# Attention rounds of nine steps with one unsplit step each, scores six steps ahead

## The diff under test

A round is nine steps: slot 0 is unsplit, slots 1 to 8 are split, taken in order from the heads. Each batch of 512 steps has 57 rounds, the last one of eight steps. The 57 unsplit steps of a batch are the whole last head (32) and the first 25 steps of the head before it; the last 7 steps of that head are split ones. The fold of its unsplit part adds onto the PSUM bank of its split sums. Over both batches there are 114 unsplit and 910 split steps (before: 128 and 896). VectorE's four subtractions of a round cover 2, 2, 2 and 2 steps (before: 1, 2, 2 and 2; the last round of a batch still does so). The unsplit steps have one exponential slot for each batch, apart from the ring of eight slots of the split steps. TensorE issues scores six steps ahead.

```diff
--- before.py
+++ after.py
@@ -38,8 +38,8 @@
     KT = M // P
     UNITS = B * H
     STEPS = KT // 2
-    NP = 8
-    LEAD = 5
+    NP = 9
+    LEAD = 6
     SCALE = float(DH) ** -0.5
     CONSTS = 2 + 3 + 9 + E + 3
     OC = 2 * DH + 1
@@ -47,8 +47,13 @@
     BOX = DH + H
-    SPLIT = H - H // NP
-    ROUNDS = B * H * STEPS // NP
+
+    BATCH_STEPS = H * STEPS
+    ROUNDS = -(-BATCH_STEPS // NP)
+    WHOLE_HEAD, MIXED = H - 1, H - 2
+    MIXED_FROM = ROUNDS - STEPS
+    SPLIT = H - 1
+    ALL_STEPS = B * BATCH_STEPS
     RESID_TILES = 124
     ONE, LOW = DH, DH + 1
@@ -148,8 +153,10 @@
         key_high, key_low = region(48, [PB * N_BANK], F16), region(56, [PB * N_BANK], F16)
         qparts = region(32, [UNITS, L], F16)
-        prob = region(64, [NP, 2 * N_BANK])
-        prob_lo = region(160.25, [NP, 2 * N_BANK], BF16)
+        prob = region(64, [NP - 1, 2 * N_BANK])
+        prob_lo = region(160.25, [NP - 1, 2 * N_BANK], BF16)
+
+        prob_whole = [region(139.5, [2 * N_BANK]), region(156, [2 * N_BANK])]
         v_sb = region(96, [B * KT, OC], F16)
         sums = region(112.25, [UNITS, LT, OC])
@@ -272,17 +279,32 @@
         def step_at(g):
-            r, j = divmod(g, NP)
-            b, rb = divmod(r, ROUNDS // B)
+            b, gb = divmod(g, BATCH_STEPS)
+            r, j = divmod(gb, NP)
             if j == 0:
-                w, step = divmod(rb, STEPS)
-                return b, SPLIT + w, step, b * (H - SPLIT) + w
-            h, step = divmod(rb * (NP - 1) + j - 1, STEPS)
-            return b, h, step, b * SPLIT + h
-
-        ALL_STEPS = ROUNDS * NP
-        last_step_of = {step_at(g)[:2]: g for g in range(ALL_STEPS)}
-
+                h, step = (WHOLE_HEAD, r) if r < STEPS else (MIXED, r - STEPS)
+                return b, j, h, step, None
+            h, step = divmod(r * (NP - 1) + j - 1, STEPS)
+            if h == MIXED:
+                step += MIXED_FROM
+            return b, j, h, step, b * SPLIT + h
+
+        def place_of(g):
+            b, gb = divmod(g, BATCH_STEPS)
+            j = gb % NP
+            return prob[:, j - 1] if j else prob_whole[b]
+
+        def used_by(g):
+
+            gb = g % BATCH_STEPS
+            return g - NP if g < BATCH_STEPS or gb >= NP else g - (BATCH_STEPS - (ROUNDS - 1) * NP)
+
+        last_split, last_whole = {}, {}
+        for g in range(ALL_STEPS):
+            b, j, h, _, _ = step_at(g)
+            (last_split if j else last_whole)[b, h] = g
+
+        LATE_PARTS = 1
         BOUND_AT = 2
         BOUND_BANK = (7, 3)
@@ -598,49 +620,61 @@
             def exponentials(g):
                 act.wait_ge(s["scores_ready"], g + 1)
-                act.wait_ge(s["prob_slot_free"], g + 1)
+                act.wait_ge(s["prob_slot_free"], used_by(g) + 1 + NP)
                 sl = 2 * (g % 2)
-                nc.scalar.activation(prob[:, g % NP], psum[:, sl:sl + 2, :].rearrange("p a n -> p (a n)"),
+                nc.scalar.activation(place_of(g), psum[:, sl:sl + 2, :].rearrange("p a n -> p (a n)"),
                                      ACT.Exp, scale=SCALE).then_inc(s["exp_done"], 1)
             def copy_sums(b, h):
-                act.wait_ge(s["prob_slot_free"], last_step_of[b, h] + 1 + NP)
+                if (b, h) == (0, 0):
+
+                    act.wait_ge(s["late_key_lo"], LATE_PARTS)
+                    act.wait_ge(s["keys_loaded1"], 16 * 6)
+                if (b, h) == (1, 0):
+
+                    act.wait_ge(s["qparts_loaded1"], 16 * 12)
+                    act.wait_ge(s["box_loaded1"], 32)
+                if h == MIXED:
+                    act.wait_ge(s["whole_folded"], 2 * b + 2)
+                else:
+                    act.wait_ge(s["prob_slot_free"], last_split[b, h] + 1 + NP)
                 nc.scalar.copy(sums[:, b * H + h].rearrange("p t c -> p (t c)"),
                                psum[:, 4 + (b * SPLIT + h) % 2, 0:LT * OC]).then_inc(s["out_slot_free"], 1)
             def read_whole(b, h):
-                act.wait_ge(s["prob_slot_free"], last_step_of[b, h] + 1 + NP)
-                if (b, h) == (0, SPLIT):
-
-                    act.wait_ge(s["late_key_lo"], 1)
+                act.wait_ge(s["prob_slot_free"], last_whole[b, h] + 1 + NP)
+                if (b, h) == (0, WHOLE_HEAD):
+
+                    act.wait_ge(s["late_key_lo"], LATE_PARTS)
                 nc.scalar.copy(whole_out[0:3 * DH + 1], psum[0:3 * DH + 1, 6 + h % 2, :]).then_inc(s["whole_read"], 1)
-            def copy_whole(b, h):
-
-                act.wait_ge(s["whole_folded"], b * (H - SPLIT) + h - SPLIT + 1)
-                nc.scalar.copy(sums[:, b * H + h].rearrange("p t c -> p (t c)"), psum[:, 6 + h % 2, 0:LT * OC])\
-                    .then_inc(s["whole_slot_free"], 1)
+            def copy_whole(b):
+
+                act.wait_ge(s["whole_folded"], 2 * b + 1)
+                nc.scalar.copy(sums[:, b * H + WHOLE_HEAD].rearrange("p t c -> p (t c)"),
+                               psum[:, 6 + WHOLE_HEAD % 2, 0:LT * OC]).then_inc(s["whole_slot_free"], 1)
             for g in range(ALL_STEPS):
                 exponentials(g)
-                for (b, h), last in last_step_of.items():
-                    if h < SPLIT and g == last + NP:
-                        if (b, h) == (1, 0):
-
-                            act.wait_ge(s["qparts_loaded1"], 16 * 12)
-                            act.wait_ge(s["box_loaded1"], 32)
-                        copy_sums(b, h)
-                    if h >= SPLIT and g == min(last + NP, ALL_STEPS - 1):
-                        read_whole(b, h)
-                    if h >= SPLIT and g == last + 2 * NP:
-                        copy_whole(b, h)
+                for b in range(B):
+                    for h in range(MIXED):
+                        if g == last_split[b, h] + NP:
+                            copy_sums(b, h)
+                    if g == last_whole[b, WHOLE_HEAD] + NP:
+                        read_whole(b, WHOLE_HEAD)
+                    if g == last_whole[b, WHOLE_HEAD] + 2 * NP:
+                        copy_whole(b)
+                    if g == min(last_whole[b, MIXED] + NP, ALL_STEPS - 1):
+                        read_whole(b, MIXED)
+                    if g == last_whole[b, MIXED] + 2 * NP:
+                        copy_sums(b, MIXED)
             act.wait_ge(s["wc_loaded"], 16)
             nc.scalar.copy(wc_hi, wc_sb).then_inc(s["wc_high"], 1)
-            copy_whole(B - 1, H - 1)
-            copy_sums(B - 1, SPLIT - 1)
+            copy_sums(B - 1, MIXED - 1)
+            copy_sums(B - 1, MIXED)
             for i in range(TT):
                 act.wait_ge(s["concat_tp"], i + 1)
@@ -1002,14 +1036,20 @@
-            with dve.Fori(0, ROUNDS) as i:
-                for first, size in ((1, 1), (2, 2), (4, 2), (6, 2)):
-
-                    dve.wait_ge(s["exp_done"], i * NP + (first + size + 2))
-                    both = prob[:, first:first + size].rearrange("p a n -> p (a n)")
+            def low_parts(before, groups):
+
+                for first, size in groups:
+
+                    dve.wait_ge(s["exp_done"], before + (first + size + 2))
+                    both = prob[:, first - 1:first - 1 + size].rearrange("p a n -> p (a n)")
                     hi = both.bitcast(BF16).rearrange("p (n two) -> p n two", two=2)[:, :, 1]
-                    nc.vector.tensor_tensor(prob_lo[:, first:first + size].rearrange("p a n -> p (a n)"), both, hi, ALU.subtract)\
-                        .then_inc(s["lo_ready"], 1)
+                    nc.vector.tensor_tensor(prob_lo[:, first - 1:first - 1 + size].rearrange("p a n -> p (a n)"), both, hi,
+                                            ALU.subtract).then_inc(s["lo_ready"], 1)
+
+            for b in range(B):
+                with dve.Fori(0, ROUNDS - 1) as i:
+                    low_parts(i * NP + b * BATCH_STEPS, ((1, 2), (3, 2), (5, 2), (7, 2)))
+                low_parts(b * BATCH_STEPS + (ROUNDS - 1) * NP, ((1, 1), (2, 2), (4, 2), (6, 2)))
             dve.wait_ge(s["wc_high"], 1)
             low_part(wc_lo, wc_sb, wc_hi).then_inc(s["wc_split"], 1)
             def split_heads(t):
@@ -1412,12 +1452,10 @@
             pe.sem_inc(s["prob_slot_free"], NP)
             pe.sem_inc(s["out_slot_free"], 2)
-            pe.sem_inc(s["whole_slot_free"], 2)
-
             def scores(g):
                 pe.wait_ge(s["exp_done"], g + 1)
-                b, h, step, _ = step_at(g)
+                b, _, h, step, _ = step_at(g)
                 if g == 1:
                     pe.wait_ge(s["v_copied"], B * PB)
@@ -1432,9 +1470,11 @@
             def values_whole(g):
-                b, h, step, n = step_at(g)
+                b, _, h, step, _ = step_at(g)
                 if step == 0:
-                    pe.wait_ge(s["whole_slot_free"], n + 1)
+                    if b:
+                        pe.wait_ge(s["whole_slot_free"], b)
+                        pe.wait_ge(s["whole_read"], 2 * b)
```

(42 more changed lines are left out.)

## The computation

```python
c = concatenate([ctx, ctx], axis=1)            # the context twice
qh = (layernorm(x) @ w_q) -> 2 x 16 heads x 512 x 32
k, v = split(c @ w_kv)                         # 32 columns each, one set for all heads
attn_prob = softmax(qh @ k.T / sqrt(32))       # 8192 different keys
out = (attn_prob @ v) over all heads, @ w_concat
```

## Baseline

| what | value |
|---|---|
| time, median of 3 runs | 1558.75 us (1557.09 to 1559.3) |
| profiled execution: its own time | 1558.29 us |
| its span | 1556.5 us |
| PE busy | 1494.0 us (96%) |
| DVE (VectorE) busy | 1347.2 us (87%) |
| ACT (ScalarE) busy | 1137.4 us (73%) |
| mean granted TensorE clock | 0.982 of full |
| PE share of the chain that ended last | 90%: scores 29%, split values 28%, unsplit values 8% |

### One profiled run, no edit

How to read it: one execution, slowest core, us unless ns; L and a number is a source line. 1 busy time by engine, 2 the same in 40 slices (tenths; PEclk the granted TensorE clock), 3 DMA queues, 4 the chain that set the end, 5 groups by cost and what they waited for, 6 DMA issues and landing times.

```text
span 1556.5 us, 43438 instructions
## 1 busy us (share of the span) xinstructions
PE 1494.0 (96%) x19272; PEld 989.5 (64%) x19272; DVE 1347.2 (87%) x1158; ACT 1137.4 (73%) x1345; POOL 35.9 (2%) x42
## 2 busy tenths in 40 slices
PE   8999599999999999999999999999999889988998
PEld 6666256666666666666666666666666578766786
DVE  3857799999999999999999999999999977675666
ACT  3436489999999999999999999999999641052111
POOL 1100500000000000000000000000000000000000
PEclk9999899999999999999999999999999899999999
DMA  9738040000000000000000000000000130410001
GB/s 357 268 112 251 19 118 2 2 2 2 2 2 2 2 2 2 2 2 2 2 2 2 2 2 2 2 2 2 2 2 2 56 122 0 118 46 1 0 1 54
DMA packets 38904, 61.42 MB, mean 39 GB/s; under 512 B 3331, under 2 KB 14659, under 8 KB 38467
## 3 DMA queue, kind: packets, MB, share of 16 engines
q1 hardware_dynamic: 38724, 58.71, 11.6%
HBM read 51.27 MB, written 2.10 MB: 34 GB/s over the span
## 4 chain that ended last, share of the span: by engine, by line
PE 90%; DVE 6%; issue 2%; ACT 2%; DMA 1%; SPq 0%; PEldq 0%; DVEq 0%; PEld 0%; ACTq 0%
PE psum L1429 29%; PE psum L1473 28%; PE psum L1227 13%; PE psum L1445 8%; PE psum L1268 3%; PE psum L1255 3%; PE psum L1611 1%; DVE late_parts L766 1%; PE psum L1612 1%; PE psum L1613 1%; ACT arena L603 1%; DVE arena L755 1%; DMA resid<-in_x_dram 0%; DMA arena<-in_ctx_dram 0%; DVE context_parts L766 0%
## 5 line engine op out<-in xcount | busy, mean ns | idle before, releaser
L1011 DVE TENSOR_TENSOR arena<-arena 128x2048 bf16<-128x2048 f32 (+1 forms) x512 | 1006.3, 2025 | 36.2 <-ACT arena L603 33.3
L603 ACT ACTIVATE arena<-psum 128x1024 f32<-128x1024 f32 x1024 | 965.2, 1028 | 75.0 <-PE psum L1429 74.4
L1473 PEld LDWEIGHTS psum<-arena 128*128 128x128 bf16 x14336 | 549.1, 98 | 226.9 <-DVE arena L1011 41.3
L1429 PE MATMUL psum<-arena 98*128 98x512 f16 x2048 | 614.3, 381 | 15.0 <-PEq L1411 12.6
L1473 PE MATMUL psum<-arena 128*128 128x65 f16 x14336 | 584.9, 193 | 1.4 <-DVE arena L1011 1.4
L1429 PEld LDWEIGHTS psum<-arena 98*128 98x128 f16 x2048 | 130.9, 98 | 128.9 <-ACT arena L603 112.9
L1227 PE MATMUL psum<-late_parts 128*128 128x512 f32 x864 | 204.7, 394 | 3.9 <-DVE late_parts L766 3.2
L1227 PEld LDWEIGHTS psum<-late_parts 128*128 128x128 f32 x864 | 162.3, 189 | 38.8 <-DVE late_parts L766 2.5
L1445 PE MATMUL psum<-arena,resid 128*33 128x512 f32 x496 | 131.4, 608 | 0.0
L783 DVE COPY arena<-psum 128x1024 f32<-128x1024 f32 x32 | 39.0, 1222 | 60.8 <-PE psum L1255 60.7
L717 ACT ACTIVATE arena<-psum 128x512 f32<-128x512 f32 x16 | 9.5, 598 | 96.9 <-PE psum L1227 96.9
(11 more groups left out here) (179 smaller groups left out, 674.9 us busy)
## 6 DMA issues: line engine op xcount, KB each, us to landing
arena<-in_ctx_dram SPq DMA_DIRECT2D x32, 1024.0 KB, 7.7
arena<-in_L_attn_w_qkv_dram SPq DMA_DIRECT2D x3, 1024.0 KB, 7.4
resid<-in_x_dram SPq DMA_DIRECT2D x4, 512.0 KB, 9.5
arena<-arena SPq DMA_DIRECT2D x8, 256.0 KB, 4.1
resid<-in_x_dram SPq DMA_DIRECT2D x2, 1024.0 KB, 6.6
arena<-in_L_ffn_Wu_dram SPq DMA_DIRECT2D x8, 256.0 KB, 5.2
arena<-in_L_ffn_Wv_dram SPq DMA_DIRECT2D x8, 256.0 KB, 5.3
arena<-in_L_ffn_Wo_dram SPq DMA_DIRECT2D x2, 1024.0 KB, 7.9
```

Source lines behind the costliest of these rows:

```text
L603: nc.scalar.activation(prob[:, g % NP], psum[:, sl:sl + 2, :].rearrange("p a n -> p (a n)"), ACT.Exp, scale=SCALE).then_inc(s["exp_done"], 1)
L1011: nc.vector.tensor_tensor(prob_lo[:, first:first + size].rearrange("p a n -> p (a n)"), both, hi, ALU.subtract)\
L1429: last = nc.tensor.matmul(psum[:, 2 * (g % 2) + a, :], kparts[0:3 * DH + 2, first:first + P], qparts[0:3 * DH + 2, b * H + h, :], start=Tr ...
L1473: mm = nc.tensor.matmul(psum[:, 4 + n % 2, t * OC:(t + 1) * OC], lhs, v, start=step == 0 and a == 0 and t == 0 and part == 0, stop=False, ...
```

## On the chip

Change in run time: -0.53%.

The changed kernel took 1550.22 us (median of 5 runs, 1547.63 to 1552.11), against 1557.76 us before (5 runs, 1556.99 to 1559.3): a ratio of 0.9947, 95% interval 0.9932 to 0.9962. That is 7.5 us less, inside the predicted range and short of the 10.7 us forecast (1558.75 - 1548). The profiled execution took 1550.65 us.

What follows compares the result with a forecast made beforehand. The prediction saw the attention loop close to three limits at once (TensorE, VectorE, ScalarE). Rounds and copies summed to 1028 us against 1038, so 10 to 11 us less: 1548 us, range 1537 to 1558.

Steps and rivals of the forecast that it cites:

- The other half of the change: Attention loop: scores one step earlier give exponential and subtraction about 0.93 us more, so most waits at round starts go.
- TensorE's sum: TensorE's work in a new attention-loop round of nine: 1.51 + 8 x 0.925 = 8.91 us; 14 steps changed take off 8 us.
- VectorE next to no slack: Attention loop: four double subtractions at 2.20 us each make VectorE's round about 8.85 to 8.95 us, leaving next to no slack.
- The strongest way to the other side: Attention loop: VectorE pays loop overhead and waits openly, round 9.15 us or more, kernel near 1563 us; chance of slower 0.07.
- The terms above TensorE's sum: Attention loop: rounds about 8.11 us before; after, rounds at 8.96 us against TensorE's 8.91, plus about 9 us for copies.
- The sum itself: Whole attention loop: 112 rounds at 8.96 us, two at 8.0 and about 9 for copies give 1028 us against 1038.
- stages before and after the loop should stay as they are: Outside the attention loop: the stages before and after it were to keep their times, with no change.

## Looking back

### Why the prediction was right, and which terms were off

**The main cause.** TensorE paces the attention loop, and the change makes 14 of its 128 unsplit steps into split ones. An unsplit step with its scores costs TensorE 1.51 us, a split one 0.925 us, which makes 14 x 0.585 = 8.2 us. The changed kernel's rounds of nine take 8.91 us, exactly 1.51 + 8 x 0.925. With VectorE's subtraction cut in half the time of the changed kernel stays (1549.79 against 1550.22 us, and 1007.66 against 1007.67 us from the second to the last unsplit step), so it is TensorE's own work that counts, though VectorE is busy 35.52 of 35.80 us. The rest of the gain from the second to the last unsplit step is 4.1 us of waits for VectorE that went, less about 2 us that copies and folds of head sums cost more: 8.2 + 4.1 - 2.1 = 10.2 us at equal work.

**The other half of the change is a condition more than a gain.** The prediction expected scores six steps ahead to remove most of the waits for VectorE. They do, but alone, in rounds of eight, they changed nothing (1558.61 against 1557.7 us), because ScalarE then waited 2.11 us in place of 1.03 for each fold, which took back 3.2 of the 4.0 us that the rounds gained. With rounds of nine and the scores left at five steps the kernel took 1574.39 us, 24 us more than with six: rounds of 9.19 us, and 182 waits of weight loads for VectorE between 330 and 1200 us. With the subtraction halved on top, five steps sufficed (1546.98 us, rounds of 8.91). As an estimate from the rows: from the start of the scores of a pair's second step to the first weight load of the pair's values TensorE takes four steps and 0.22 us, 3.9 us in all, or, with six ahead, five steps and 0.22 us, 4.8 us. In the kernel with rounds of nine and five ahead such scores started at 604.06 us, the exponential at 604.70, and the subtraction ran from 605.76 to 608.05 us: 4.0 us. With five steps that just doesn't fit. The kernel before had the same five steps and paid only 4.1 us for such waits. Why rounds of nine pay so much more isn't shown. A likely reason is that VectorE has next to nothing left with which to catch up: back to back its subtractions started 2.21 us apart, 8.83 of the 8.91 us of a round. The prediction counted on fewer waits from this half and didn't see that without it the change would have been a loss.

**TensorE's sum: right.** 8.91 us a round was forecast and measured, and the steps kept their prices.

**VectorE next to no slack: right, and harmless.** Four double subtractions were put at 8.85 to 8.95 us a round; four rounds took VectorE 35.52 us, 8.88 each. The round was put at 8.96 us, 0.05 us above TensorE's sum, and 8.91 was measured where no copy falls.

**The strongest way to the other side did not come.** VectorE's loop overhead was feared to push the round to 9.15 us. With six steps ahead weight loads waited for VectorE once between 330 and 1230 us. With five the round became 9.19 us, and by late data, not by overhead: across the end of VectorE's loop its subtractions started 2.21 us apart (605.76 and 607.97 us), as they did inside it.

**The terms above TensorE's sum: too high on both sides, and the errors cancelled.** The prediction took 8.11 us a round before, some 15 us above TensorE's sum over the loop, and for the changed kernel 0.05 us a round and 9 us for copies, 14.6 us. From the second to the last unsplit step the rounds stood 12.6 us above TensorE's sum before and 10.7 us after. That the forecast of the difference held there (some 10 us, and 10.15 measured) is in part luck. The 10.7 us are 24 copies at 0.15 us, 3.6 us, and some 7 us at the three ends of unsplit heads inside the loop, with their folds. On the side of the kernel before, waits for VectorE cost 4.1 us (halving its subtraction took the stretch from 1018.75 to 1014.68 us). The change took that away and lost about 2 us elsewhere: a head now ends every fourth round at the same place, and all its copies show, while with the subtraction halved only 12 rounds of the kernel before showed one.

**The sum itself.** 112 x 8.96 + 2 x 8.0 + 9 is 1028.5 us, 9.6 us below the 1038 us of the kernel before. The prediction read this as 10 to 11 us and forecast 10.7, so about 1 us of its miss is in this reading.

**The step that failed: "stages before and after the loop should stay as they are".** From the last unsplit step to the end the changed kernel took 3.05 us more in the profiled pair, where the prediction put nothing, and about 1.4 of them belong to the change. After the last unsplit step the input x is loaded, and the next stage waits for it. VectorE's wait at the end of the loop, in the kernel before and then in the changed one:

```profile
1235.21 0.55 DVE L1031 RECIPROCAL arena<-arena 128x64 f32<-128x64 f32 x1 [1.20 <-DMA resid<-in_x_dram]
```

```profile
1225.96 0.55 DVE L1071 RECIPROCAL arena<-arena 128x64 f32<-128x64 f32 x1 [3.37 <-DMA resid<-in_x_dram]
```

From the start of the last unsplit step this took 1235.21 - 1225.84 = 9.37 us before and 1225.96 - 1215.19 = 10.77 us after. All three profiles with rounds of eight have 9.4 us and all four with rounds of nine 10.7 to 11.2 us, so about 1.4 us belong to the change. The two loads were issued 1.1 us after that step's start in both kernels (at 1226.93 and 1216.29 us), so it is the time from issue to landing that grew (median 7.3 us against 6.6). Why the same 2 MB land later wasn't tried and stays open. The other 1.6 us of the tail, from there to the end, can't be put down to the change: this rest took 321.3 to 322.4 us in the three profiles with rounds of eight and 320.2 to 322.9 us in the four with rounds of nine.

The start of the loop was no constant either, though the prediction put its first round at the price of all others. In the changed kernel the first scores started at 185.67 us, 5.3 us earlier than before, and yet the second unsplit step began 0.43 us later: 21.85 us from the one to the other, against 16.13 before. With rounds of nine, six steps ahead and half the subtraction, which gives TensorE the same work, it was 18.78 us. So a round of nine and a sixth step of scores, in part at the low clock, put about 2 us more there (2.7 against the kernel before, 1.7 against that kernel with half the subtraction, 17.06 us). Another 3.1 us are TensorE's first split values coming late, and more steps at the low clock, where a split step took 1.73 us (198.99 to 200.72 us) in place of 0.925. GpSimd and VectorE in the changed kernel:

```profile
187.06 7.95 POOL L488 TENSOR_TENSOR arena<-arena 128x4096 f16<-128x4096 f32 x1
```

```profile
189.93 13.83 DVE L1046 TENSOR_TENSOR arena<-arena 128x2048 bf16<-128x2048 f32 x4 [5.76 <-ACT arena L625]
...
204.99 35.63 DVE L1046 TENSOR_TENSOR arena<-arena 128x2048 bf16<-128x2048 f32 x16 [1.23 <-ACT arena L625]
```

The first four subtractions took 13.83 us, while four take 8.9 later: 4.9 us more, and GpSimd's instruction ended 5.1 us after the first of them had started. That first one took 7.23 us in place of 2.28 and ended 2.2 us after GpSimd's. The Trainium skill, page SBUF — State Buffer, section "SBUF: two separate sides", says that a VectorE instruction with two SBUF inputs and a GpSimd one that reads SBUF take a shared pair of ports in turn, each for its whole length; these rows agree with it. TensorE waited for the first of them:

```profile
197.30 1.04 PE L1516 MATMUL psum<-arena 128*128 128x65 f16 x16 [0.81 <-DVE arena L1046]
```

So the early start of the scores was lost here: the split values waited for the subtraction, and that for GpSimd. How much of this is in every run is open. Over all profiles the second unsplit step began at 206.97 to 208.43 us with rounds of eight and at 205.98 to 208.57 with rounds of nine. The head start was in this profile and in no other (188.76 to 190.96 us in the others), as VectorE's instruction before the loop took 5.14 us here and 7.8 to 8.6 in the others.

### What to carry to other kernels

Count an engine's time per round step by step from the timeline before changing the mix of steps: the sum for the engine that paces (here 1.51 + 8 x 0.925) gave the new round to 0.01 us, while another engine at 99% cost nothing. An engine without slack may still be unable to make up for a late start. Where an edit takes its slack, look whether the producer must run further ahead in the same edit; here either half alone was worth nothing or cost 16.7 us. Look also at what is tied to a fixed place in the round (a fold, a copy, a load after the last step of a kind), as that is where part of the gain leaked.

### What was not expected of the hardware

TensorE's busy time hardly shows that it is being held up. The changed kernel, and then the one with rounds of nine and scores five steps ahead, from 600 to 700 us (us, busy us of PE, PEld, DVE, ACT and POOL with counts, granted clock, DMA share, GB/s):

```profile
600.00:700.00 100.00, 100.00 (x1686) 64.45 (x1683) 99.12 (x46) 94.78 (x104) 0.00 (x0) 1.00 0.01 2
```

```profile
600.00:700.00 100.00, 98.96 (x1632) 61.30 (x1631) 97.26 (x44) 92.91 (x102) 0.00 (x0) 1.00 0.01 2
```

In the kernel with five steps ahead PE counts as busy 1% less and did 3.2% fewer matmuls (1632 against 1686); the weight loads, 4.9% less busy, show it. The Trainium skill, page Perfetto Trace Analysis, section "Identifying the Most-Contended Engine", says that matmul busy time is a poor measure of how close TensorE is to its limit and that the busy share of weight loads is one of the good ones; here the trace agrees.

The granted clock at the start of the loop was 0.50, the lower of the two levels (1.2 GHz), until about 201 us before and 203 us after. That was 10 us after the first scores before (190.96 us), with gaps of 0.26 and 0.20 us in TensorE's work, and 17 us after them in the changed kernel (185.67 us), with gaps of 0.26, 0.20, 0.20 and, at 197.30, 0.81 us. In the changed kernel with half the subtraction it rose at about 202 us, 12 us after the first scores. An early start of the scores thus brought no early rise, and what held the clock down longer isn't shown. From 200 to 205 us the mean granted clock was 0.92 before and, in the changed kernel, 0.68:

```profile
200.00:205.00 5.00, 5.00 (x70) 3.42 (x68) 3.77 (x3) 3.37 (x5) 0.00 (x0) 0.68 0.66 161
```
